# Turning the values with one product behind a transfer, in a fused attention and feed-forward kernel

### Which function is being tuned?

```python
def attn(x, Wc_down, Wq_up, Wkv_up, Wc_proj):      # x: layernormed, 16 x 512 x 128
    latent = x @ Wc_down
    q = (latent @ Wq_up).reshape(B, T, 16, 8)
    kv = latent @ Wkv_up
    k, v = kv[..., :8], kv[..., 8:]
    att = softmax(causal(einsum('bthd,bsd->bhts', q, k) / sqrt(8)))
    return einsum('bhts,bsd->bthd', att, v).reshape(B, T, 128) @ Wc_proj

x = x + attn(layernorm(x), ...)
x = x + ffn(layernorm(x), ternary_weight, bias, act_scale)   # quantised input
```

### Which lines change?

SyncE copies the 8 rows of values into a new tile `v_rows` of 32 rows by 128 tokens: row 4d+n holds channel d of token block n. One product with a unit matrix turns all 32 rows, in place of four products (one per block, each with 16 rows of which 8 are values). VectorE's copy reads the result in the new order. TensorE waits for the transfer before the product, VectorE before it overwrites `k_r`, and SyncE for the product of the turn before. The transfer stands in SyncE's queue behind the near keys and ahead of the queries.

```diff
+        v_rows = sb("v_rows", [NT * D, 128], F32)
...
                     move_near_keys(it, ring)
+
+                    if it > 0:
+                        sp.wait_ge(aux_filled, aux_use(it - 1, "Qv") + 1)
+                    sp.dma_start(v_rows[:, :], k_r[KQ:KV, :]).then_inc(v_moved, 16)
                     move_queries(it, ring, q1, 0, q1_done)
...
                     if slot == 6 and q:
+                        wait(pe, v_moved, (it + 1) * 16)
                         aux_wait(it, "Qv")
-                        for n in range(NT):
-                            s = pe.matmul(aux_ps[:, 16 * n:16 * n + 16], k_r[64:KV, 128 * n:128 * n + 128],
-                                          ident[64:KV, 64:KV], start=True, stop=True)
-                        s.then_inc(aux_filled, 1)
+                        pe.matmul(aux_ps[:, 0:NT * D], v_rows[:, :], ident[0:NT * D, 0:NT * D],
+                                  start=True, stop=True).then_inc(aux_filled, 1)
...
                     if at == (1, 3) and q:
                         wait(dve, k1_done, it + 1)
                         wait(dve, kf_done, it)
+                        wait(dve, v_moved, it * 16)
                         dve.tensor_tensor(k_r[:, :], aux_ps[0:KV, :], k1[:, :], ALU.subtract).then_inc(aux_free, 1)
...
                         for e in range(2):
                             s = dve.tensor_copy(v[:, :, 48 * e:48 * e + D],
-                                                aux_ps[:, 0:NT * 16].rearrange("p (n d) -> p n d", n=NT)[:, :, KQ - 64:KV - 64])
+                                                aux_ps[:, 0:NT * D].rearrange("p (d n) -> p n d", n=NT))
                         s.then_inc(aux_free, 1)
```

More of the change, by code:

```diff
@@ L211, in program @@
         k_moved = sem("k_moved")
+        v_moved = sem("v_moved")
         far_moved = sem("far_moved")
```

### What does the profiler show before the change?

The page is one execution under the profiler, slowest core; times in us unless marked ns, Lnnn a source line. Parts: engine busy times, 40 slices in busy tenths (PEclk is TensorE's granted clock), DMA queues, the critical chain, the costliest instruction groups (busy, mean ns, idle before and its releaser), DMA issues.

```text
span 660.7 us, 13592 instructions
## 1 busy us (share of the span) xinstructions
PE 591.8 (90%) x4808; PEld 320.4 (48%) x4808; DVE 495.8 (75%) x1259; ACT 444.0 (67%) x894; POOL 453.3 (69%) x638
## 2 busy tenths in 40 slices
PE   3469999999899999999999989999999999999960
PEld 1225455555455555555555545555554555554320
DVE  5267767887788888888888878888888887878123
ACT  3113766877768786777768676777767687767741
POOL 2332757868687777868697867868696876858652
PEclk9976999999999999999999989999999999999996
DMA  4462130414132231414141221404141222200100
GB/s 97 118 150 65 30 108 8 130 19 119 35 89 64 50 87 37 119 19 127 27 114 40 76 61 28 126 19 131 23 118 36 73 57 47 82 18 19 35 17 16
DMA packets 83892, 43.48 MB, mean 66 GB/s; under 512 B 30672, under 2 KB 83728, under 8 KB 83728
## 3 DMA queue, kind: packets, MB, share of 16 engines
q1 hardware_dynamic: 82752, 42.34, 25.4%
q10 hardware_dynamic: 1072, 0.27, 0.2%
HBM read 8.66 MB, written 4.19 MB: 19 GB/s over the span
## 4 chain that ended last, share of the span: by engine, by line
PE 30%; POOL 26%; ACT 14%; SPq 12%; issue 9%; DMA 4%; DVE 3%; ACTq 1%; POOLq 0%; DVEq 0%
POOL probs L851 14%; PE pv_ps L414 11%; ACT probs L553 10%; PE max_ps L441 7%; SPq L310 5%; PE score_ps L392 4%; DMA q_rows<-m_parts 3%; SPq L296 3%; POOL ln L820 3%; POOL kf L893 2%; DVE neg_max L677 1%; ACT xqT L622 1%; POOL k L891 1%; PE score_ps L395 1%; PE aux_ps L423 1%
## 5 line engine op out<-in xcount | busy, mean ns | idle before, releaser
L677 DVE TENSOR_REDUCE neg_max<-max_ps 128x1 f32<-128x352 f32 (+15 forms) x768 | 377.2, 525 | 110.2 <-PE max_ps L441 107.0
L553 ACT ACTIVATE probs<-score_ps 128x512 f32<-128x512 f32 x640 | 345.7, 605 | 118.4 <-PE score_ps L392 100.7
L851 POOL TENSOR_SCALAR_AFFINE_SELECT probs<-probs 128x512 f32<-128x512 f32 x256 | 277.8, 1100 | 130.4 <-ACT probs L553 130.2
L441 PE MATMUL max_ps<-k_max,q_rows 104*128 104x32 bf16 (+15 forms) x1024 | 243.0, 303 | 13.5 <-DVE neg_max L677 8.3
L414 PE MATMUL pv_ps<-probs,v_ones 128*32 128x512 f32 (+3 forms) x2048 | 178.5, 443 | 11.3 <-POOL probs L851 5.3
L441 PEld LDWEIGHTS max_ps<-k_max,q_rows 104*128 104x128 bf16 x1024 | 123.0, 149 | 131.3 <-DVE neg_max L677 81.9
L392 PE MATMUL score_ps<-q_rows,k_rows 107*128 107x512 bf16 x256 | 87.6, 385 | 6.4 <-DMA q_rows<-m_parts 6.2
L414 PEld LDWEIGHTS pv_ps<-probs,v_ones 128*32 128x32 f32 x2048 | 47.9, 109 | 77.5 <-issue 58.6
L395 PE MATMUL score_ps<-q_rows,k_rows 107*128 107x384 bf16 x256 | 77.4, 328 | 2.3 <-ACT probs L553 2.2
L396 PE MATMUL score_ps<-q_rows,k_rows 107*128 107x128 bf16 x256 | 55.7, 218 | 0.0
L399 PE MATMUL score_ps<-q_rows,k_rows 107*128 107x256 bf16 x256 | 40.9, 273 | 0.6 <-ACT probs L553 0.2
(11 more groups left out here) (89 smaller groups left out, 526.5 us busy)
## 6 DMA issues: line engine op xcount, KB each, us to landing
q_rows<-q SPq DMA_DIRECT2D x144, 128.0 KB
xa<-in_L_attn_x_dram SPq DMA_DIRECT2D x16, 256.0 KB, 4.9
xr<-in_L_attn_x_dram SPq DMA_DIRECT2D x64, 64.0 KB, 2.4
out_dram<-o_sb SPq DMA_DIRECT2D x64, 64.0 KB, 2.1
k_max<-kf SPq DMA_DIRECT2D x16, 144.0 KB
k_max<-kf SPq DMA_DIRECT2D x16, 108.0 KB
q_rows<-one_hot SPq DMA_DIRECT2D x3, 512.0 KB, 5.3
q_rows<-m_parts SPq DMA_DIRECT2D x96, 8.0 KB, 2.6
```

The lines of the kernel that those rows point to most:

```text
L441: s = pe.matmul(max_ps[:, k % 3, n * width:n * width + width], half[:, i:8 * T:NTILE], k_max[ring][0:K_MAX, n64, PAIR * second:PAIR * seco ...
L553: act.activation(probs[kind][:, 512 * n:512 * n + 512], score_ps[:, (ring + chunk) % 3], ACT.Exp, scale=SCALE).then_inc(exp_done, 1)
L677: dve.tensor_reduce(neg_max[:, p, tiles[0]:tiles[0] + n], src, AX_X, ALU.max, negate=True).then_inc(max_done, 1)
L851: pool.affine_select(out=v, in_=v, compare_op=ALU.is_ge, fill=0.0, base=0, pattern=[[0, 4], [1, TQ], [TQ, 8]], channel_multiplier=-1).then ...
```

### How fast was the old version?

| | |
|---|---|
| time, median of 3 | 664.43 us |
| profiled execution, its own time | 662.45 us |
| span of its trace | 660.7 us |
| granted TensorE clock | 0.972 of full speed |
| PE busy | 591.8 us, 90% |
| DVE busy | 495.8 us, 75% |
| POOL busy | 453.3 us, 69% |
| ACT busy | 444.0 us, 67% |
| chain that ended last | PE 30%, POOL 26%, ACT 14%, SyncE's queue 12%, DMA 4% |

### What was expected?

The prediction took the chain through GpSimd's masks, then SyncE's full queue ahead of the maxima's rows, as the bound: 664.4 + 5 (later rows) - 3 (saving getting through), about 666 us, range 657 to 674.

### Faster or slower?

Change in run time: +1.1%.

The changed kernel takes 672.41 us (median of 20 runs, 666.3 to 679.26) against 664.0 us for the kernel before (median of 20 in the same comparison, 659.55 to 668.8). The ratio is 1.0108, with a 95% interval of 1.0078 to 1.0138: slower by about 7 us. Some executions of a kernel run more than 1.5% above its fastest one; the medians count them, the ratios and intervals do not.

A forecast was written before the change was run, and what follows sets the result against it.

The forecast's parts named there:

- Relieved of 0.75 us a turn: TensorE, two instructions in place of eight: relieved of some 0.75 us a turn, 12 us in all, the most possible.
- It does not arrive: TensorE's 12 us saving is not expected to arrive: TensorE meets waits for GpSimd's masks and the maxima's rows earlier.
- the products' wait for GpSimd's masks: TensorE's products at 309.26 us wait on GpSimd's masks; TensorE, earlier by 0.75 us, would meet that wait earlier.
- Everything behind the new transfer moves back by one issue, worth 5 us: SyncE's queue: maxima's rows about 0.65 us later; 3 us in five turns, 2 us in the other eleven.
- The new transfer's own landing: Issued near 299 us, there by 302 to 304, about when TensorE wants it; no wait counted, little margin.
- The way to the other side: Slack at maxima's rows over 0.65 us in most turns, GpSimd's masks earlier: two thirds of 12 us arrive, 656 us; faster by over 1%: 0.15.
- the 3 that get through: Some 3 us set against the delay, for turns in which TensorE's saving gets through.

### Why was the prediction right, and which of its steps missed?

**The main cause.** The new transfer takes 0.71 us of SyncE's queue in every turn, and that queue issues without a pause from the first key transfer to the maxima's rows (three transfers of 8 KB with the score maxima), some 15 us. The rows go out later by it, TensorE's first scores of the next batch wait for them, and the kernel gets slower. The transfer alone, read by nobody, made the kernel before 1.29% slower (0.87 to 1.72), where the whole change made it 1.08% slower (0.78 to 1.38); with the one product in place and as many transfers, each issued behind the maxima's rows, the kernel was not slower but 0.5% faster (0.2 to 0.8). TensorE's wait for the rows was 6.2 us in 5 turns before, 11.3 us in 10 turns in the changed kernel and 13.0 us with the transfer alone. The rows were issued 12.6 us after the turn's first key transfer in the last two and 11.9 us before, and their landing took no longer (medians of 3.1 to 3.2 us in all three).

**"Relieved of 0.75 us a turn".** The forecast took two of eight instructions at the old pitch. Measured from the product's start to the next work it was 0.67 us (1.00 before, 0.33 after): close.

**"It does not arrive", and why.** The forecast was that the saving is met again at a wait, some 3 us of 12 getting through. With the one product and no new transfer after the first sequence 2.2 us got through (0.33%, interval 0.02 to 0.64), so the size held. The wait that was named did not: it was to be the products' wait for GpSimd's masks. That wait is 0.22 us in the turn shown both before and after, and 5.3 and 5.9 us in all. What grew came before it. ScalarE, which gets its scores earlier, runs into the second layernorm's terms from GpSimd, and TensorE then into ScalarE:

```profile
306.97 0.88 ACT L563 ACTIVATE z<-x,ln 128x128 f32<-128x128 f32 x2 [0.25 <-POOL ln L859]
```

is the turn before the change, and the same turn after it:

```profile
311.77 0.88 ACT L569 ACTIVATE z<-x,ln 128x128 f32<-128x128 f32 x2 [0.92 <-POOL ln L866]
...
313.18 0.34 PE L402 MATMUL score_ps<-q_rows,k_rows 107*128 107x384 bf16 x1 [0.50 <-ACT probs L559]
...
314.06 0.64 PE L421 MATMUL pv_ps<-probs,v_ones 128*32 128x256 f32 x8 [0.22 <-POOL probs L858]
```

The brackets hold the idle time before and what ended it: 0.25 became 0.92 us. From the turn's first key transfer to the products behind the masks it takes 12.53 us before (296.73 to 309.26) and 12.56 us after (301.50 to 314.06): the 0.67 us are gone by then. GpSimd has not moved: its masks start 11.4 us after the first key transfer in both (308.11 and 312.91). So these lines make GpSimd the limit there, as forecast, but by its layernorm terms through ScalarE. Over the execution that wait of ScalarE went from 10.6 to 20.0 us, and TensorE's for ScalarE at these scores from 2.2 to 8.2 us:

```profile
ACT z L563 <- POOL ln L859: 10.6, 15, 5.7
PE score_ps L395 <- ACT probs L553: 2.2, 3, 1.5
```

```profile
ACT z L569 <- POOL ln L866: 20.0, 16, 6.6
```

This is read from traces; no run made GpSimd's terms earlier.

**"Everything behind the new transfer moves back by one issue, worth 5 us": the term that was mis-sized.** The direction was right, and the issue took 0.71 us (0.65 was forecast). The growth of the wait was also right, 5.1 us (11.3 less 6.2). But this term was too small as a whole: the transfer alone cost 8.6 us (1.29% of 663.42; 10.9 us by the medians). The forecast priced the wait only. It left out what often follows a long one, and that is a fall of TensorE's granted clock:

```profile
386.00:388.00 2.00, 0.32 (x3) 0.08 (x1) 2.00 (x4) 1.05 (x3) 1.81 (x3) 1.00 0.29 81
388.00:390.00 2.00, 1.60 (x7) 0.50 (x11) 0.40 (x2) 0.98 (x2) 1.32 (x1) 0.58 0.00 0
390.00:392.00 2.00, 2.00 (x18) 0.71 (x11) 0.38 (x1) 0.10 (x1) 0.00 (x0) 0.57 0.03 8
392.00:394.00 2.00, 2.00 (x21) 1.08 (x19) 1.96 (x4) 1.75 (x4) 0.59 (x1) 1.00 0.00 0
```

These are windows of the kernel before (bounds, length, then PE, PEld, DVE, ACT and POOL busy with counts, PE's clock, DMA share, GB/s). TensorE is busy 0.32 of 2 us at the wait for the maxima's rows, and for the next 4 us the clock is 0.58 and 0.57, so mostly at the lower of its two levels, 1.2 GHz in place of 2.4. That turn takes 39.9 us: 36.2, the wait of 2.1, and 1.6 for the clock. The changed kernel has two such turns:

```profile
280.00:282.00 2.00, 1.32 (x11) 0.60 (x15) 1.48 (x2) 0.91 (x2) 2.00 (x2) 0.94 0.11 31
282.00:284.00 2.00, 2.00 (x15) 0.71 (x8) 0.51 (x2) 0.18 (x2) 0.10 (x1) 0.50 0.00 0
284.00:286.00 2.00, 2.00 (x12) 1.13 (x10) 1.34 (x3) 1.80 (x4) 0.54 (x1) 0.71 0.00 0
...
506.00:508.00 2.00, 2.00 (x20) 0.68 (x19) 0.59 (x1) 1.09 (x2) 0.27 (x1) 0.76 0.00 0
508.00:510.00 2.00, 2.00 (x9) 1.05 (x8) 1.25 (x2) 1.11 (x3) 0.00 (x0) 0.50 0.00 0
510.00:512.00 2.00, 2.00 (x17) 0.93 (x16) 1.32 (x2) 1.64 (x4) 1.09 (x1) 0.89 0.04 8
```

They take 39.5 and 40.3 us with waits of 1.6 and 2.4 us, each 1.7 us more than 36.2 and the wait. The kernel before with the transfer alone has three (waits of 2.2, 1.7 and 2.1 us; turns of 40.1, 39.5 and 40.0 us). So its trace has 6.8 us more of waiting than before, and two clock falls more, 3.3 us: 10.1 of the 12.9 us by which the two traces differ. The Trainium skill's page "TensorE: Matmul & The Clock Gate", Part 1, says that the array's clock is halved by default and that activity releases it; the windows agree, 0.50 behind an idle stretch. That a fall follows is not certain, though. In the traces of the kernel before, the changed kernel and those with only the new transfer or only the one product (four traces), six of the ten turns with a wait of 1.5 us or more have one; a wait of 2.6 us had none in its turn. And in the kernel before with the input behind the maxima's rows the clock was 0.50 from 518 to 520 us with no such wait, and TensorE busy for 1.77 us or more of every 2 us ahead of it. No run kept the waits without the falls; their price is read from turns of the traces, not from a kernel.

**The new transfer's own landing.** The forecast counted no wait for it. None of the turns after the first shows TensorE waiting for it; the small margin that was forecast held. Only in the first sequence, with the pipeline still empty, TensorE stood 4.2 us.

**The way to the other side.** It needed slack at the maxima's rows in most turns and GpSimd's work moving forward with TensorE. Neither holds: waits appear in twice as many turns, GpSimd's masks come no earlier, and with the rows early (the input's load issued behind them, no wait for them at all) four products and one product have the same turn, 36.2 us.

**The number.** The time forecast, 666 us, was low by 6 us: the delay was sized at 5 us and cost 8.6. With 8.6 for the 5 and 2.2 for the 3 that get through, the sum is 664.4 + 8.6 - 2.2, about 671 us. The measured 672.41 us lies near the upper end of the range (657 to 674), and the outcome, slower by 1.08% (0.78 to 1.38), had been given 0.30 against 0.55 for a change within 1%. So the range held by its width; the way the loss arises was right.

### What carries over to other kernels?

An engine that issues transfers in order has a budget like any other: list its issues from the first that becomes ready to the last that someone waits for, and see whether it pauses. Here it didn't, so one more issue of 0.71 us ahead of three 8 KB transfers cost more than six TensorE instructions saved, while the same issue behind them cost nothing. Moving a load that nobody was waiting for behind them made the kernel before 1.1% faster and the changed kernel 0.9% faster than before: the order of the queue was worth more than the product, and the change as a whole brought nothing in that order either. And a saving on the busiest engine (90% busy) is worth only what the next wait leaves of it: read the first waits behind the place, on the other engines as well.

### What did the runs show of the hardware?

- A transfer of 16 KB kept SyncE's queue for 0.71 us, the 8 KB ones of the maxima's rows about 0.6 us each, the 128 KB ones of the queries 0.61 us, the 256 KB one of the input 0.46 us: in this queue the cost does not follow the size. The Trainium skill's page "DMA: Bandwidth & Descriptors", section "Issuing engines are not separate DMA queues", says that the time to initiate a transfer is "usually small relative to the DMA itself". For one of the maxima's rows it was 0.60 of a median 2.3 us from issue to landing here. But in a full queue it was the issue and not the moving of the new transfer's bytes that cost time, as the same number of transfers issued behind the maxima's rows showed (0.9949 of before against 1.0108).
- In the six turns with a fall of the granted clock a wait of 1.6 to 2.4 us went with 3.3 to 4.1 us more than the usual 36.2 us, as a stretch at a lower clock (0.50 to 0.76 in windows of 2 us) followed it.
- The maxima's rows, issued just behind a 256 KB load, landed a median 3.1 to 3.2 us after issue; with that load issued behind them it was 2.3 us.
- The landing of all the maxima's rows took from 2.1 to 5.6 us in the changed kernel, and at most 4.5 us with the load behind them. What makes the longest ones, of which one (5.6 us) stands in the turn with the longest wait, was not tried.
